# Two rings in an fp32 encoder: three weight slots for two, four operand slots for five

### Which function is being tuned?

```python
def enc(W1, b1, g, be, W2, b2):
    h = jax.nn.gelu(_ln(x @ W1.T + b1, g, be), approximate=False)
    return (h @ W2.T + b2).reshape(Bsz, N, D)
sr = enc(er_W1, ..., er_b2)
si = enc(ei_W1, ..., ei_b2)
# then: complex attention over N=4, phase interference, a tower of three layers -> y (1024 x 1)
```

### What was edited?

The ring of split weights gets a third slot, the ring of split operand pairs loses its fifth. One slot of either takes the same room, high and low part together. All waits that count slots follow.

```diff
-        SLOTS, RAWS, WS = 5, 4, 2
+        SLOTS, RAWS, WS = 4, 4, 3
         b_hi = m.sb("b_hi", [P, SLOTS, 2, HALF], R32)
         b_lo = m.sb("b_lo", [P, SLOTS, 2, HALF], R32)
...
         w_hi = m.sb("w_hi", [P, WS, 2, 512], R32)
         w_lo = m.sb("w_lo", [P, WS, 2, 512], R32)
```

### What did one profiled run look like?

One profiled execution on the slowest core, in us unless ns is written; L12 is line 12 of the kernel. 1 busy time (PEld: TensorE's weight loads), 2 busy tenths in 40 slices (PEclk: granted clock), 3 DMA queues, 4 the chain that ended last, 5 costly groups with the idle time before them and its releaser, 6 DMA issues. The chain is left out here.

```text
span 3251.9 us, 34531 instructions
## 1 busy us (share of the span) xinstructions
PE 2840.4 (87%) x12152; PEld 2299.7 (71%) x12152; DVE 2133.9 (66%) x2635; ACT 1093.8 (34%) x1563; POOL 874.9 (27%) x616
## 2 busy tenths in 40 slices
PE   7998788999999698979999995899979777767788
PEld 6876567788777576868888884777767666555666
DVE  4688868755797769742232124989956989999354
ACT  3333353224334343222111120333343334333354
POOL 1144424101352506000000000110116666666200
PEclk9999999999999899989999998999989889888899
DMA  7453235675543244654333337999942111122431
GB/s 253 149 181 136 97 103 169 231 237 179 178 170 118 104 125 160 223 173 180 142 142 144 153 142 187 205 223 205 235 150 76 39 39 45 39 71 94 156 110 45
DMA packets 200283, 472.12 MB, mean 145 GB/s; under 512 B 19762, under 2 KB 87346, under 8 KB 186100
## 3 DMA queue, kind: packets, MB, share of 16 engines
q1 hardware_dynamic: 191712, 422.20, 41.5%
q10 hardware_dynamic: 7204, 48.24, 3.6%
q0 software_dynamic: 1264, 0.34, 0.1%
HBM read 372.15 MB, written 98.57 MB: 145 GB/s over the span
## 5 line engine op out<-in xcount | busy, mean ns | idle before, releaser
L51 PE MATMUL enc_acc<-enc_b_hi,enc_w_hi 128*128 128x512 f32 x1792 | 723.3, 404 | 141.4 <-DVE enc_w_lo L517 138.8
L52 PE MATMUL enc_acc<-enc_b_lo,enc_w_hi 128*128 128x512 f32 x1792 | 713.0, 398 | 0.0
L53 PE MATMUL enc_acc<-enc_b_hi,enc_w_lo 128*128 128x512 f32 x1792 | 711.7, 397 | 0.0
L51 PEld LDWEIGHTS enc_acc<-enc_b_hi,enc_w_hi 128*128 128x128 f32 x1792 | 345.8, 193 | 244.7 <-issue 95.7
L517 DVE TENSOR_TENSOR enc_w_lo<-enc_w_raw,enc_w_hi 128x1024 fp32r<-128x1024 f32 x224 | 332.0, 1482 | 277.4 <-ACT enc_w_hi L402 277.3
L402 ACT ACTIVATE enc_w_hi<-enc_w_raw 128x1024 fp32r<-128x1024 f32 x224 | 236.8, 1057 | 628.0 <-PE enc_acc L53 334.8
L53 PEld LDWEIGHTS enc_acc<-enc_b_hi,enc_w_lo 128*128 128x128 f32 x1792 | 345.0, 193 | 74.2
L52 PEld LDWEIGHTS enc_acc<-enc_b_lo,enc_w_hi 128*128 128x128 f32 x1792 | 345.9, 193 | 71.0 <-issue 1.0
L512 DVE TENSOR_TENSOR enc_w_raw<-enc_w_raw 128x1024 f32<-128x1024 f32 x160 | 297.3, 1858 | 62.4 <-DMA enc_w_raw<-in_w_enc 61.5
L51 PE MATMUL sup_bank<-sup_w_hi,sup_a_hi 128*128 128x512 f32 x512 | 218.5, 427 | 114.6 <-POOL sup_a_lo L1302 93.7
L345 POOL TENSOR_TENSOR enc_b_tmp<-enc_block 128x1024 f32<-128x1024 f32 x32 | 96.4, 3012 | 589.2 <-DVE enc_b_lo L524 463.5
(11 more groups left out here) (188 smaller groups left out, 5151.7 us busy)
## 6 DMA issues: line engine op xcount, KB each, us to landing
enc_w_raw<-in_w_enc SPq DMA_DIRECT2D x384, 512.0 KB, 4.3
qkv<-proj_stage_d SPq DMA_DIRECT2D x32, 1024.0 KB, 3.9
attn_kk<-qkv SPq DMA_DIRECT2D x64, 512.0 KB, 18.0
qkv<-proj_stage_a ACTq DMA_DIRECT2D x24, 1024.0 KB, 3.9
proj_s_raw<-s SPq DMA_DIRECT2D x18, 1024.0 KB, 7.5
sup_a_raw<-attn SPq DMA_DIRECT2D x68, 256.0 KB, 3.2
s<-enc_block SPq DMA_DIRECT2D x64, 256.0 KB, 5.5
attn_q<-qkv SPq DMA_DIRECT2D x32, 512.0 KB, 15.2
```

Source lines behind the costliest of these rows:

```text
L51: nc.tensor.matmul(out, ah, bh, start=first, stop=False)
L52: nc.tensor.matmul(out, ah, bl, start=False, stop=False)
L53: return nc.tensor.matmul(out, al, bh, start=False, stop=last)
```

### How fast was the old version?

| | |
|---|---|
| time, median of 3 runs | 3257.62 us (3252.48 to 3258.48) |
| profiled execution | 3253.82 us, span 3251.9 us |
| busy: PE, PEld, DVE, ACT, POOL | 2840.4, 2299.7, 2133.9, 1093.8, 874.9 us |
| mean of one weight high part (L402) / low part (L517) / sum (L512) | 1057 / 1482 / 1858 ns |
| mean of one operand high part (L421, from a block) / low part (L524, from a block) | 1045 / 1456 ns |
| GpSimd's operand sums (L345, in place) | 48, mean 3292 ns |

### What happened to the run time?

New time over old: 1.0122, so slower.

With four operand slots and three weight slots the kernel takes 3297.4 us (3295.66 to 3299.52) against 3258.05 us for the kernel before (four runs of each): ratio 1.0122, 95% interval 1.0109 to 1.0134, or 39.4 us slower.

A forecast was written before the change was run, and what follows sets the result against it. The prediction took late split weights, behind ScalarE's in-order pair wait, to hold up TensorE in starved encoder stretches. Of 8 to 16 times 2 us at most it took +7 us, after slack and lead, giving 3265 us, between 3232 and 3292.

The forecast's parts named there:

- the wait and its place: ScalarE's in-order list, steps 5 to 0: next weight's high part comes behind the pair's wait for item 4+k, 1.04 us later.
- the third weight slot's lead: Encoder weight splits: lead saved in fed stretches could be spent in starved ones; the fourth operand slot takes that away.
- The direction: Whole kernel: chances of 0.28 for faster, 0.26 for the same and 0.46 for slower.
- what stands behind the pair's wait: ScalarE's list: the next weight's high part; VectorE then does the pair's low part, 2.24 us beside GpSimd, ahead of the weight's.
- step from a fed to a starved stretch: Encoder GEMMs: some 2 us lost at each, two to four per GEMM, 8 to 16 times 2 us at most.
- slack and lead: Encoders: part of the loss hides in slack, lead won in items 2 to 5 gives some back; +7 us taken.
- A smaller slip: Fed encoder stretches: 1.04 + 2.2 + 2.2 = 5.5 us at the slow rate fits below an item's 5.8 us.
- The other side: Starved encoder stretches: lead survives, 20 begin with 2 us more, 40 of 138.8 us go, about 3218 us; faster has 0.28.

### Why was the prediction right in its direction and wrong in its size?

**The main cause.** Every fp32 operand is split into a high part (ScalarE) and a low part (VectorE), and the parts of an operand pair sit in a ring of slots. A product of half-size blocks is eight items of 24 matmuls. With the ring's fifth slot gone, the high part of the next product's pair k waits for item 4+k of the running product, one item later than before, and it stands in ScalarE's list ahead of other work. ScalarE waits there 275.2 us in all, where the kernel before did not wait at all. Taking the slot away alone, with two weight slots, took the kernel from 3256.5 to 3297.7 us, 41.2 us longer and as far as the whole change took it (3297.4 us). With the pairs prepared one step later and two weight slots this wait was 3.1 us, and four operand slots cost the same as five (3277.7 and 3277.3 us). With three weight slots and the later step the wait was still 118.8 us, but the time was back at 3254.8 us. With the norm's statistics put ahead of the pair it was 269.7 us, and 24.5 us came back. So the price is set less by the length of the wait than by what stands behind it.

**Right: the wait and its place.** The prediction said that the fourth slot puts a wait for the running item into ScalarE's list, and that this takes back the third weight slot's lead. Both are what the runs show. At the step where the pairs are prepared now, two and three weight slots take the same time (3297.7 and 3297.4 us). One step later the third slot is worth about 0.6%: the kernel goes from 1.0054 to 0.9994 of the time before. The lead is real, but a longer wait ahead of it in the same list spends it. The direction was the likeliest of three outcomes for the prediction, at a chance of 0.46.

**Wrong: the size, 3265 us forecast and 3297.4 us measured.** The step that failed is the account of what stands behind the pair's wait. The prediction took it to be the next weight's split alone, at some 2 us in each step from a fed to a starved stretch (fed: TensorE has its weights; starved: it waits for them). It put 8 to 16 such steps at 16 to 32 us at most and took 7 us after slack and lead; the 7 us were chosen, not worked out. The products of the encoders without norm work or input loads lost 8.9 us in all. That is near 7 us, but no run shows that these are the steps that were meant, so the agreement may be luck. The list was cut short after its first entry, and two entries more made up the rest:

- The layer norm's statistics. ScalarE takes them out of PSUM in the same step, behind the pair. At the first norm they were ready at 306.55 us and read at 313.01 us, 6.5 us later, TensorE stood 2.2 us at each of the four norms for its bank, and the norm and GELU behind them started late. The eight products around the norms lost 23.8 us. With the statistics put ahead of the pair 24.5 us came back, of which 6.8 us were gained in products in which the change had cost nothing. So some 18 of the 23.8 us are shown to hang on this order; the rest is not taken apart.
- The loads of the second encoder's input. SyncE waits for the last pair's low part before it overwrites the blocks, and weight loads are queued behind. The last three products of the second GEMM lost 9.6 us; with these loads issued some steps later 11.3 us came back, and the three products took 133.3 us, against 132.9 us before the change.

23.8, 9.6 and 8.9 us are the 42.3 us by which the encoders grew in the profiled executions. Across all three, 14.2 us are not standing but longer matmuls, which the prediction did not price: TensorE was busy 1304.8 us in the encoders in place of 1290.6 us, at a mean granted clock of 0.96 in place of 0.97.

**A smaller slip.** The prediction said that in a fed stretch the pair's high part and the two low parts fit into an item, 5.5 us below 5.8 us. The 5.8 us run from an item's first matmul to the end of its last, which is 0.39 us long, while starts follow one another every 0.23 us. Items follow one another every 5.44 us, as the changed kernel's pair waits show in a fed stretch:

```profile
694.37 1.06 ACT L421 ACTIVATE enc_b_hi<-enc_block 128x1024 fp32r<-128x1024 f32 x1 [3.43 <-PE enc_acc L53]
...
699.81 1.06 ACT L421 ACTIVATE enc_b_hi<-enc_block 128x1024 fp32r<-128x1024 f32 x1 [3.43 <-PE enc_acc L53]
```

At VectorE's slow rate the three take 1.04 + 2.24 + 2.21 = 5.49 us, which is 0.05 us too long; in the stretch shown GpSimd stands idle, each low part takes 1.22 us, and they fit. No run shows what share of the 8.9 us this has.

**The other side.** The strongest way to a faster kernel was that the third slot's lead survives into starved stretches, worth 40 us. With the pairs prepared where they are now it did not survive. One step later the third slot gave about half of this: 3277.7 us with two weight slots and 3254.8 us with three, where the kernel before took 3261.1 and 3256.5 us beside them.

### What carries over to other kernels?

A ring that loses a slot moves a wait by one use, and in an engine that runs one list in order the price is set by everything listed behind that wait: read on to the end of the step and to other queues that wait for the result (here the norm's statistics and SyncE's loads; the products in which they lie lost 33.4 of 42.3 us), not only to the next instruction. A slot added to one ring can give nothing while a wait of another ring stands ahead of it in the same list (3297.7 us with two weight slots, 3297.4 us with three); look in the list of waits for the one that takes its place. Before a slot is paid for, see whether the step that fills it can be put where its wait has ended already, and measure that step by itself: with five operand slots and two weight slots, preparing the pairs later cost 16 us.

### What did the runs show of the hardware?

A queue's wait cost more than its own length. SyncE stood 8.8 us at the most at line 273, which loads the second encoder's input, but two loads of 2 MB went out ahead of the weights when it ended; the DMA engines, idle until 708 us, were then 97% busy at 352 GB/s to 724 us, and ScalarE waited 15.81 us for a weight of 512 KB.

VectorE's sum of two weight blocks (line 512) takes 1.22 us alone and 3.41 us beside GpSimd. In the changed kernel's timeline:

```profile
263.31 6.72 POOL L369 TENSOR_TENSOR enc_block<-enc_block 128x1024 f32<-128x1024 f32 x2
270.00 6.74 POOL L345 TENSOR_TENSOR enc_block<-enc_block 128x1024 f32<-128x1024 f32 x2
```

```profile
267.71 3.41 DVE L512 TENSOR_TENSOR enc_w_raw<-enc_w_raw 128x1024 f32<-128x1024 f32 x1
271.04 1.27 DVE L536 TENSOR_TENSOR enc_block<-enc_block,enc_acc 128x512 f32<-128x512 f32 x2
...
602.85 2.47 DVE L536 TENSOR_TENSOR enc_block<-enc_block,enc_acc 128x512 f32<-128x512 f32 x4
...
607.50 1.22 DVE L512 TENSOR_TENSOR enc_w_raw<-enc_w_raw 128x1024 f32<-128x1024 f32 x1
```

The sum that starts at 267.71 us ends at 271.12 us, 1.1 us after GpSimd's second operation has ended at about 270.03 us, so nearly all of its usual 1.22 us can lie behind that end. The two additions from 271.04 us (line 536), which read one operand from PSUM, take 0.64 us each beside GpSimd; the four from 602.85 us, with GpSimd idle since 599.57 us, take 0.62 us each. The Trainium skill, "SBUF — State Buffer", section "SBUF: two separate sides", says that a VectorE operation with two SBUF inputs and a GpSimd operation that reads SBUF lock each other out of a shared pair of ports for a whole instruction; these rows agree, with 3.41 us in place of 1.22 us.
